# A two-layer recurrent network: the last group's second layer norm in all eight PSUM banks

**Profiler page.** How to read it: one execution, slowest core, us unless ns; L and a number is a source line. 1 busy time by engine, 2 the same in 40 slices (tenths; PEclk the granted TensorE clock), 3 DMA queues, 4 the chain that set the end, 5 groups by cost and what they waited for, 6 DMA issues and landing times.

```text
span 1038.9 us, 11845 instructions; the slowest of 8 cores (1026.3 to 1038.9 us)
## 1 busy us (share of the span) xinstructions
PE 814.7 (78%) x3903; PEld 383.5 (37%) x3974; DVE 678.3 (65%) x1142; ACT 652.7 (63%) x829; POOL 94.7 (9%) x118
## 2 busy tenths in 40 slices
PE   2376559899587798986999999989999996467770
PEld 1352214444244343332454444435544442333220
DVE  5748759833466377687732489884238889529994
ACT  5678859946567667556587455567744555545661
POOL 0035300000200000010200001110000111000000
PEclk9999989999889899899899999999999999569885
DMA  8993169598756546666600023341003335102322
GB/s 248 346 348 109 62 182 329 194 283 266 176 184 218 158 147 122 144 154 129 126 16 1 1 31 48 50 65 54 1 0 24 46 53 65 27 1 12 29 21 20
DMA packets 31611, 116.61 MB, mean 112 GB/s; under 512 B 4352, under 2 KB 4608, under 8 KB 30272
## 3 DMA queue, kind: packets, MB, share of 16 engines
q1 hardware_dynamic: 21536, 88.58, 27.3%
q0 software_dynamic: 10016, 27.27, 17.6%
HBM read 98.01 MB, written 17.83 MB: 111 GB/s over the span
## 4 chain that ended last, share of the span: by engine, by line
PE 41%; issue 22%; ACT 13%; DMA 10%; DVE 9%; SPq 2%; POOL 1%; DVEq 0%; ACTq 0%; POOLq 0%
PE ps L361 13%; PE ps L397 11%; PE ps L371 10%; DMA stage<-l1p 5%; PE ps L459 3%; DMA stage<-w2p 3%; DMA w1f<-w1p 2%; ACT stage L890 2%; ACT hq L896 2%; ACT absdump L825 1%; SPq L251 1%; ACT x1n L956 1%; DVE w1q L634 1%; ACT xslot L964 1%; DVE l1q L639 1%
## 5 line engine op out<-in xcount | busy, mean ns | idle before, releaser
L397 PE MATMUL ps<-xslot,l1q 128*128 128x512 bf16 x1005 | 248.0, 406 | 47.8 <-DVE l1q L639 22.3
L361 PE MATMUL ps<-xslot,w1q 128*128 128x512 bf16 x994 | 237.9, 391 | 20.1 <-DVE w1q L634 10.8
L397 PEld LDWEIGHTS ps<-xslot,l1q 128*128 128x128 fp8e4 x1024 | 102.9, 103 | 186.8 <-issue 86.7
L371 PE MATMUL ps<-hq,w2q 128*128 128x512 bf16 x751 | 168.5, 379 | 0.8
L361 PEld LDWEIGHTS ps<-xslot,w1q 128*128 128x128 fp8e4 x1024 | 99.0, 100 | 137.1 <-issue 40.6
L896 ACT ACTIVATE hq<-ps,vp 128x512 bf16<-128x512 f32 x128 | 87.4, 693 | 74.2 <-PE ps L361 73.8
L371 PEld LDWEIGHTS ps<-hq,w2q 128*128 128x128 fp8e4 x768 | 75.1, 98 | 90.6
L1017 ACT ACTIVATE l_al<-l_al 128x512 f32<-128x512 f32 x32 | 20.2, 630 | 121.4 <-DVE l_al L680 121.4
L890 ACT ACTIVATE stage<-stage,scl 128x1024 int32<-128x1024 f32 x64 | 71.4, 1142 | 35.9 <-DMA stage<-w2p 18.1
L643 DVE TENSOR_REDUCE absc<-stage 128x1 f32<-128x1024 f32 x56 | 67.4, 1210 | 39.3 <-DMA stage<-l1p 29.7
L1058 POOL DMA_DIRECT2D outT<-l_c x32 | 28.2, 881 | 603.0 <-DVE l_c L714 603.0
(11 more groups left out here) (169 smaller groups left out, 1221.3 us busy)
## 6 DMA issues: line engine op xcount, KB each, us to landing
stage<-l1p SPq DMA_DIRECT2D x61, 512.0 KB, 4.9
stage<-w2p SPq DMA_DIRECT2D x58, 512.0 KB, 7.0
w1f<-w1p SPq DMA_DIRECT2D x8, 2048.0 KB, 40.1
outT<-l_c POOLq DMA_DIRECT2D x33, 256.0 KB, 6.0
xtile<-x SPq DMA_DIRECT2D x16, 512.0 KB, 14.8
xring<-xT POOLq DMA_DIRECT2D x27, 256.0 KB, 4.7
outT<-xring POOLq DMA_DIRECT2D x27, 256.0 KB, 5.2
xnspill<-xslot POOLq DMA_DIRECT2D x1, 1024.0 KB, 4.9
```

Source lines behind the costliest of these rows:

```text
L361: m = e.matmul(bank(b), w1q[p][:, c * 128:(c + 1) * 128], X[g][:, c, :], start=(c == 0), stop=(c == DC - 1))
L371: m = e.matmul(bank(b), w2q[j][:, c * 128:(c + 1) * 128], hq[j][:], start=(j == 0), stop=(j == J - 1))
L397: m = e.matmul(bank(w), l1q[4 * c + w][:, d * 128:(d + 1) * 128], src[:, d, :], start=(d == 0), stop=(d == DC - 1))
```

**Old kernel.**

| what | before |
|---|---|
| median of 3 runs | 1038.34 us (1034.01 to 1074.85) |
| the profiled execution's own time | 1040.41 us |
| its span on the slowest core | 1038.9 us |
| PE busy | 814.7 us (78%) |
| DVE busy | 678.3 us (65%) |
| ACT busy | 652.7 us (63%) |

**Reference program.**

```python
def bitlinear(x, W, b):                      # layer 1: W_x, W_dt
    w_scale = mean(abs(W)) + 1e-05
    W_q = clip(round(W / w_scale), -1, 1) * w_scale
    x_absmax = clip(max(abs(x), axis=-1, keepdims=True), 1e-05, None)
    s = 127.0 / x_absmax
    x_q = clip(round(x * s), -128.0, 127.0) / s
    return einsum('btd,od->bto', x_q, W_q) + b

xn = layernorm(x)                            # layer 0
s = attn0(xn)
g = silu(ffn0(xn))                           # ternary weights, 1024 -> 4096 -> 1024
x = x + s * g
xn = layernorm(x)                            # layer 1: the second norm
s = attn1(xn)                                # two bitlinears of xn, gates, a scan over the tokens
g = silu(einsum('bsi,oi->bso', xn, w_ternary * scale))
return x + s * g
```

**Modification.** For the last group alone the norm is written anew. All four tiles are transposed at once, two banks each, into all eight banks, and stay there. VectorE takes the statistics of every tile and also its maximum and minimum, before any scaling. The scalars of all four tiles (reciprocal deviation, scale of the rounding, bias) are then made in one set of operations on four columns. ScalarE makes from the banks the scaled tile (for the rounding) and the normalised tile; VectorE rounds the scaled one to bf16 in one operation; TensorE transposes both back into the tile's own two banks, and ScalarE and VectorE copy one each to where `l1` reads it. The token scales take one matmul over 512 columns instead of four over 128. VectorE does the last two epilogue steps (`ep`) ahead of the tail of the recurrence (`l1_tail`) instead of after it. The groups 0 to 2 keep the old norm. The names of new semaphores are left out of the diff.

```diff
--- before.py
+++ after.py
@@ -95,6 +95,13 @@
         x1n = (at("x1n0", YT, [128, D], F32), at("x1n1", YT + 4 * 2048, [128, D], F32))
         xn1t = at("xn1tok", YT + 2 * 2048, [128, D], BF16)
         qt = at("qtok", YT + 3 * 2048, [128, D], BF16)
+
+        LG = G - 1
+        xsl = [at("xsl%d" % k, Y + 4096 * k, [128, D], F32) for k in range(2)]
+        xnl = [at("xnl%d" % k, ZU + 4096 * k, [128, D], BF16) for k in range(2)]
+        ql = [at("ql%d" % k, ZU + 4096 * (2 + k), [128, D], BF16) for k in range(2)]
+        dgl = at("diagl", ZU + 4096 * 4, [128, GW], F32)
+        lst = at("lnsmall", ZU + 4096 * 5, [128, 64], F32)
         xr = [at("xring%d" % k, YX + 2048 * k, [128, GW], F32) for k in range(3)]
         sg = [at("sgate%d" % k, YX + 3 * 2048 + 2048 * k, [128, GW], F32) for k in range(2)]
         rrow = at("rhorow", YX + 5 * 2048, [128, GW], F32)
...
@@ -490,9 +500,39 @@
                     ffn2(g, c)
                 omm(g, 6, 6)
                 omm(g, 7, 7)
-            for p in range(J):
-                ln2_at(G - 1, p)
-            e.wait_ge(s_e3, 4 * G)
+
+            e.wait_ge(s_gate, LG * DC)
+            e.wait_ge(s_silu, G * DC)
+            e.wait_ge(s_t, G * DC)
+            e.wait_ge(s_cast, G * DC)
+            for tt in range(TT):
+                for c in range(DC):
+                    m = e.matmul(ps[:, 1024 * tt + 128 * c:1024 * tt + 128 * (c + 1)], X[LG][:, c, tt * 128:(tt + 1) * 128], identb[:],
+                                 start=True, stop=True)
+                m.then_inc(s_tl, 1)
+
+            def last_back(tt, q):
+                e.wait_ge(s_xsl, tt + 1)
+                if q:
+                    e.wait_ge(s_bf, tt + 1)
+                    e.wait_ge(s_ql, tt + 1)
+                else:
+                    e.wait_ge(s_xnl, tt + 1)
+                src = (ql if q else xnl)[tt % 2]
+                for c in range(DC):
+                    m = e.matmul(ps[:, 1024 * tt + 128 * c:1024 * tt + 128 * (c + 1)], src[:, c * 128:(c + 1) * 128], identb[:],
+                                 start=True, stop=True)
+                m.then_inc(s_tq if q else s_tf, 1)
+
+            last_back(0, False)
+            for tt in range(1, TT):
+                last_back(tt, False)
+                last_back(tt - 1, True)
+                if tt == 2:
+                    e.wait_ge(s_bq, 1)
+                    e.matmul(bank(0), onesf[:], dgl[:], start=True, stop=True)._wait_ge(s_dgl, 1).then_inc(s_rhl, 1)
+            last_back(TT - 1, True)
+            e.wait_ge(s_bq, TT)
             e.wait_ge(s_rrow, G)
             for c in range(DC):
                 l1(G - 1, c)
@@ -764,14 +804,70 @@
             for c in range(DC):
                 ep(0, c, c)
             rec_n = 0
+            def last_norm():
+                for tt in range(TT):
+                    e.bn_stats(bst[:, 12 * tt:12 * tt + 6], bank(2 * tt))._wait_ge(s_tl, tt + 1)
+                    n = dv(e.bn_stats(bst[:, 12 * tt + 6:12 * tt + 12], bank(2 * tt + 1)))
+                    e.tensor_reduce(amx[:, tt:tt + 1], pair(2 * tt), AxX, Alu.max)
+                    e.wait_ge(s_c, n)
+                    m = e.bn_aggr(mv[:, 2 * tt:2 * tt + 2], bst[:, 12 * tt:12 * tt + 12])
+                    m.then_inc(s_stl, 1)
+                    n = dv(e.tensor_reduce(amx[:, 4 + tt:5 + tt], pair(2 * tt), AxX, Alu.min))
+                mean, big, least = mv.rearrange("p (k two) -> p k two", two=2)[:, :, 0], amx[:, 0:4], amx[:, 4:8]
+                am, rec, sr, sb, nm = [amx[:, 8:12], amx[:, 12:16], lst[:, 0:4], lst[:, 4:8], rs4[:, 4:8]]
+
+                e.wait_ge(s_stl, TT)
+                e.wait_ge(s_c, n)
+                n = dv(e.tensor_sub(big, big, mean))
+                n2 = dv(e.tensor_sub(least, mean, least))
+                e.wait_ge(s_c, n2)
+                n = dv(e.tensor_max(am, big, least))
+                e.wait_ge(s_rsl, 2)
+                n3 = dv(e.scalar_tensor_tensor(nm, mean, -1.0, rs4[:, 0:4], Alu.mult, Alu.mult))
+                e.wait_ge(s_c, n)
+                n = dv(e.tensor_mul(am, am, rs4[:, 0:4]))
+                e.wait_ge(s_c, n)
+                n = dv(e.tensor_scalar(am, am, 1e-5, None, Alu.max))
+                e.wait_ge(s_c, n)
+                n = dv(e.reciprocal(rec, am))
+                e.wait_ge(s_c, n)
+                n = dv(e.tensor_scalar(rec, rec, 127.0, None, Alu.mult))
+                e.wait_ge(s_c, n)
+                e.tensor_mul(sr, rec, rs4[:, 0:4])
+                e.tensor_mul(sb, rec, nm).then_inc(s_scl, 1)
+                n = dv(e.tensor_scalar(am, am, 1.0 / 127.0, None, Alu.mult))
+                e.wait_ge(s_c, n)
+                for tt in range(TT):
+                    m = e.tensor_scalar(dgl[:, 128 * tt:128 * (tt + 1)], identf[:], am[:, tt:tt + 1], None, Alu.mult)
+                m.then_inc(s_dgl, 1)
+
+            def last_quant(tt):
+                if tt >= 2:
+                    e.wait_ge(s_tq, tt - 1)
+                e.tensor_scalar(ql[tt % 2][:], xsl[tt % 2][:], M23, M23, Alu.add, Alu.subtract)._wait_ge(s_xsl, tt + 1).then_inc(s_ql, 1)
+
+            def last_q_back(tt):
+                e.tensor_copy(X[QS[LG]][:, :, tt * 128:(tt + 1) * 128], pair(2 * tt).rearrange("p (c t) -> p c t", t=128))._wait_ge(
+                    s_tq, tt + 1).then_inc(s_bq, 1)
+
             for g in range(1, G + 1):
-                for p in range(J):
+                if g == G:
+                    ep(LG, 6, 6)
+                    ep(LG, 7, 7)
+                    l1_tail(LG - 1, DC - 1, rec_n)
+                    last_norm()
+                    last_quant(0)
+                    for tt in range(1, TT):
+                        last_quant(tt)
+                        last_q_back(tt - 1)
+                    last_q_back(TT - 1)
+                for p in range(J if g < G else 0):
                     if g > 1:
                         if p == 0:
                             l1_tail(g - 2, DC - 1, rec_n)
-                        if g <= G and p == 1:
+                        if p == 1:
                             ep(g - 1, 6, 6)
-                        if g <= G and p == 2:
+                        if p == 2:
                             ep(g - 1, 7, 7)
                     if g == 1 and not act_abs(p):
                         absw(l1_col(l1_block(p)), ("a1", p), s_absd)
@@ -987,20 +1083,50 @@
                     cast(0, c - 2)
             cast(0, 6)
             cast(0, 7)
+            def last_scaled(tt):
+                if tt >= 2:
+                    e.wait_ge(s_ql, tt - 1)
+                e.activation(xsl[tt % 2][:], pair(2 * tt), Act.Identity, scale=lst[:, tt:tt + 1], bias=lst[:, 4 + tt:5 + tt])._wait_ge(
+                    s_scl, 1).then_inc(s_xsl, 1)
+
+            def last_normed(tt):
+                if tt >= 2:
+                    e.wait_ge(s_tf, tt - 1)
+                e.activation(xnl[tt % 2][:], pair(2 * tt), Act.Identity, scale=rs4[:, tt:tt + 1], bias=rs4[:, 4 + tt:5 + tt]).then_inc(s_xnl, 1)
+
+            def last_norm_back(tt):
+                e.activation(X[LG][:, :, tt * 128:(tt + 1) * 128], pair(2 * tt).rearrange("p (c t) -> p c t", t=128), Act.Copy)._wait_ge(
+                    s_tf, tt + 1).then_inc(s_bf, 1)
+
             for g in range(1, G + 1):
-                for p in range(J):
+                if g == G:
+                    for c in (5, 6, 7):
+                        cast(LG, c)
+                    vv = mv.rearrange("p (k two) -> p k two", two=2)
+                    e.activation(rs4[:, 0:4], vv[:, :, 1], Act.Ln, bias=c_eps)._wait_ge(s_stl, TT).then_inc(s_rsl, 1)
+                    e.activation(rs4[:, 0:4], rs4[:, 0:4], Act.Exp, scale=-0.5)._wait_ge(s_rsl, 1).then_inc(s_rsl, 1)
+                    e.wait_ge(s_f2, G * DC)
+                    last_scaled(0)
+                    last_normed(0)
+                    for tt in range(1, TT):
+                        last_scaled(tt)
+                        last_normed(tt)
+                        last_norm_back(tt - 1)
+                    last_norm_back(TT - 1)
+                    e.activation(rrow[:], bank(0), Act.Copy)._wait_ge(s_rhl, 1).then_inc(s_rrow, 1)
+                for p in range(J if g < G else 0):
                     if g > 1 and p == 1:
                         cast(g - 1, 5)
                     if g > 1 and p == 2:
                         cast(g - 1, 6)
                     if g > 1 and p == 3:
                         cast(g - 1, 7)
-                    if g < G:
-                        gelu(g, p)
+                    gelu(g, p)
                     if g == 1 and act_abs(p):
                         absa(p)
                     ln2_at(g - 1, p)
-                rho_out(g - 1)
+                if g < G:
+                    rho_out(g - 1)
                 if g == 1:
                     e.wait_ge(s_scd, 3)
                     for b in range(4):
```

(3 more changed lines are left out.)

**Predicted.** The prediction took a tile-by-tile ping-pong between ScalarE and VectorE as the stage's bound. Its terms summed to 32.2 us from 883.4, so `l1` near 916, some 8.5 us earlier: 1030 us, between 1023 and 1037.

**Outcome.** About level: a run takes 0.42% less time than it did.

| | before | after |
|---|---|---|
| median of 20 runs each | 1037.48 us (1029.95 to 1112.68) | 1032.72 us (1027.37 to 1132.64) |
| ratio | | 0.9958, 95% interval 0.9939 to 0.9977 |
| profiled execution, its own time | 1040.41 us | 1027.91 us |
| its span, core of the page | 1038.9 us | 1026.1 us (longest of the eight: 1026.2) |
| PE / DVE / ACT busy | 814.7 / 678.3 / 652.7 us | 809.4 / 685.5 / 643.5 us |

The kernel is faster by 0.42%, or 4.4 us of 1037 (0.23% to 0.61%, 2.4 to 6.3 us).

The account below looks back on a forecast made before the run.

Parts of the forecast that it names:

- The forecast of the stage from the statistics on: Last group's second norm, first statistics to first `l1` matmul: 32.2 us from about 883.4, against 39.3 us before.
- the small operations: Between statistics and ScalarE's passes: about ten operations of 0.15 us each, once instead of four times, 1.5 us.
- Statistics and extremes: Start of the last group's norm, on VectorE: 5.7 us of statistics plus eight reductions, with some overlap, 14.7 us.
- ScalarE's twelve passes with their stall: After the small operations: eight passes of 1.1 us and four evictions of about 0.95, 12.6 us, plus about 1 us stall.
- the last transpose and VectorE's copy: End of the stage, just before the first `l1` matmul: the last transpose and its copy on VectorE take 2.4 us.
- The reductions' price: Maximum and minimum over every tile: eight added reductions of about 1.22 us, all on VectorE and on the path.
- four round trips of 7.7 us each: Old per-tile loop before `l1`: ScalarE and VectorE ping-pong tile by tile, 31 of the stage's 39.3 us.
- TensorE, called nearly idle: In the old stage before `l1`: TensorE is nearly idle, the bound being the ping-pong between ScalarE and VectorE.
- The step that failed: Before the statistics: epilogue ahead of the recurrence's tail hides transposes, removes most of VectorE's idle 1.96 us; start about 883.4.
- the stage's gain: Whole changed stage up to the first `l1` matmul: `l1` starts near 916, some 8.5 us earlier, 0.8% of the whole.
- The way in which it could have ended slower: Per-tile loop: ScalarE's passes still one tile at a time at 7.7 us, plus the reductions' extra 9 us: about 1045 us.

**Why the prediction was right, and where it missed.**

**The main cause.** The kernel is 0.42% faster because the last group's second norm, beside which nothing else can run, now keeps all four tiles in PSUM, so that ScalarE goes from tile to tile without waiting: its passes take 13.50 us with 0.9 us of waits, where the old loop's took 29.83 us with 8.3 us of waits. From the first statistics to the first `l1` matmul it takes 32.25 us instead of 39.03 (medians of eight cores). With the same work but one tile at a time it took 44.97 us, and the kernel 1046.2 us against 1038.75 us of the kernel before beside it: within the changed kernel the overlap is worth 12.7 us, and without it the change is a loss of 0.78%. That the overlap is needed is thus shown. That it would be enough is not: ScalarE also makes three passes for each tile instead of five, and the overlap with the old five passes was not run. By the old passes' 21.55 us of busy time, back to back in place of the 13.50 us, it is estimated at about 40 us, no gain.

**The account.** The extremes are what the new norm adds: leaving out the four minima shortened the stretch from the statistics to `l1` by 4.4 us. The four maxima were not left out by themselves; at a spacing of 1.12 us each (883.27 to 884.39 us) they are estimated at 4.5 us. One tile at a time and without these 8.9 us, the changed kernel would by these numbers need 36.1 us (44.97 - 8.9), some 3 us less than the kernel before. These 3 us are what the work that is no longer done (second transposes, scalars made per tile, the rounding pass on ScalarE) is worth, less the overlap that the old loop already had; they are a difference, and neither part was measured by itself.

**The forecast of the stage from the statistics on was right**, in the sum and nearly in each term: 32.2 us foreseen, 32.25 measured. That the sum came so near is in part luck, since two misses cancel in it: the small operations came out 0.5 us longer, the statistics with the extremes 0.4 us shorter. Statistics and extremes 14.7 us foreseen, 14.3 measured; the small operations 1.5 and 1.98 us; ScalarE's twelve passes with their stall 13.6 and 13.5 us (898.35 us to the end of the last copy at 911.85); the last transpose and VectorE's copy 2.4 and 2.5 us. The reductions' price came out near their rows' 1.22 us, at a spacing of 1.09 to 1.12 us. The picture of the loop before was looser: "four round trips of 7.7 us each" is a mean. The first passes of the first and the last tile lay 20.0 us apart (893.50 to 913.47 us), and the last tile with all that follows took 11.0 us, to 924.45. TensorE, called nearly idle, was busy for 12.78 of the loop's 29.83 us, though it was not the bound. The Trainium skill's page "VectorE: DVE Perf Modes", section "The perf-mode tier table (the rule you actually need)", says that `tensor_reduce` has only the 1× mode; by that page's 0.96 GHz, 1,024 elements at one a cycle are an estimated 1.07 us, and the trace agrees, with 1.09 us from a minimum to what follows it.

**The step that failed** is that the epilogue, put ahead of the recurrence's tail, would let the statistics start 1.7 us earlier. They started 0.5 us later: 10.85 us after VectorE's last recurrence scan of the group before, where it was 10.39 us before the change. The old order had VectorE idle for 1.96 us before the statistics, and the prediction counted that wait as gone without asking what the moved steps would wait for. The last of them reads a piece of x that lands in a ring of three buffers. Its load was issued at 873.81 us, once ScalarE had read the buffer's last content, and VectorE waited 1.78 us for it; for the gate's matmul it waited 0.73 us more. In the old order the load was issued at 877.16 us and landed 4.7 us later, some 0.6 us before the last addition read it at 882.46: the addition found it there, so that wait was not in the trace of before (core 2):

```profile
877.16 0.55 POOL L1049 DMA_DIRECT2D xring<-xT  x1 [3.41 <-ACT xslot L921]
...
882.46 0.69 DVE L661 TENSOR_TENSOR xring<-sgate,xring 128x512 f32<-128x512 f32 x1
```

With the last two epilogue steps put back behind the recurrence's tail, all else as changed, the stage (from that scan to the first `l1` matmul) was 42.54 us, no longer than the changed kernel's 43.11; with the last piece of x loaded ahead into a buffer of its own the statistics started 8.94 us after the scan and the stage was 41.26 us. That is 1.9 of the 2.2 us by which the stage's gain, foreseen as 8.5 us, fell short at 6.3. (Its own terms, 1.7 us and 39.3 less 32.2 us, add up to 8.8; it stated 8.5.) On such loads the Trainium skill's page "DMA: Bandwidth & Descriptors", section "Anatomy of one DMA — SWDGE (gpsimd) path", gives a fit of 2.0 us plus the bytes over 436 GB/s, an estimated 2.6 us for 256 KB; the traces show more: this load landed 3.2 us after its issue, with the addition 3.3 us after it (873.81 to 877.15), and the one in the trace of before took 4.7 us. The measured times decide.

**The whole.** 1030 us was foreseen (1023 to 1037), 1032.72 measured. Of the 8 us foreseen the runs show 4.4, with 2.4 to 6.3 as the interval; the traces' 6.3 us for the stage lies at its edge. The tail behind the stage, from the first `l1` matmul to the end, does not give the difference back (112.4 us before, 111.8 after), and with the old order of epilogue and recurrence tail, or with the last piece of x in its own buffer, the time moved by 7.1 and 7.6 us where the stage moved by 6.9 and 8.2. Whether the changed kernel loses anything outside the stage, or its runs came out a little high, stays open; no run points to a loss.

The way in which it could have ended slower, ScalarE still going tile by tile, was a real one: forced on the kernel, it took 7.14 us for each tile and 1046.2 us in all, where about 1045 us was foreseen for it.

**What to carry to other kernels.**

In a stretch with nothing beside it, look at what a tile's chain waits for and at how many passes the busiest engine makes: keeping all tiles in PSUM paid for 8.9 us of extra reductions on the path and still gained, because ScalarE's passes, three for each tile instead of five, then ran back to back. When work is moved earlier, look at the arrival of each of its inputs in the old trace, not only at the idle time that it is to fill; an input that was never waited for may have been just in time, as here, by 0.6 us. And compare two traces from a common event close to the change: here the executions differed by 12.5 us, and the stage by 6.3.

**What the runs showed of the hardware.**

Ten small operations on four columns took 1.98 us, though each is busy for 0.15 to 0.18 us. The timeline after the change shows why: here an operation that waits for the one before it starts 0.28 us after it (898.08 after 897.80), and one that doesn't starts 0.08 us after (898.16).

```profile
897.80 0.17 DVE L834 TENSOR_SCALAR amx<-amx 128x4 f32<-128x4 f32 x1
898.08 0.16 DVE L836 TENSOR_TENSOR lnsmall<-amx,rs 128x4 f32<-128x4 f32 x1
898.16 0.15 DVE L837 TENSOR_TENSOR lnsmall<-amx,rs 128x4 f32<-128x4 f32 x1
```

TensorE's granted clock stood at 0.50, its lower level of 1.2 GHz, through the statistics and most of the loop. On core 5 after the change it rose to 1.00 (2.4 GHz) at about 910.70 us, after TensorE had been busy for 4.60 of 4.61 us; it fell back at about 914.10, after 3.40 us with 1.16 us of work, just ahead of the first `l1` matmul at 914.33, and rose again after another 3.19 us of unbroken work (the first busy column is PE, the number behind the five counts the granted clock):

```profile
906.09:910.70 4.61, 4.60 (x28) 3.10 (x29) 2.62 (x4) 3.88 (x4) 0.00 (x0) 0.50 0.00 0
910.70:914.10 3.40, 1.16 (x17) 0.84 (x15) 2.45 (x2) 1.51 (x2) 0.00 (x0) 1.00 0.02 5
914.33:917.52 3.19, 3.19 (x8) 1.14 (x9) 0.00 (x0) 0.00 (x0) 0.00 (x0) 0.50 0.00 0
```

So the first `l1` matmuls ran at the lower level for 3.2 us there; on six other cores it was 2.9 to 3.2 us, and on core 6 none. Before the change it was 5.3 us on core 2 and 3.0 to 3.5 us on the other seven. That this explains the 0.6 us by which the tail behind the stage is shorter is not shown: in the kernel whose last piece of x has its own buffer, seven cores began `l1` with the clock at 1.00, and their tails still lay between 110.0 and 113.5 us.
